# Turning the edge counts inside the first dense graph layer, with the running minimum taken from the masks as they are made

## The chip, the cores and the metric

One core of one Trainium2 chip runs the whole program. The metric is the device time in microseconds (us) of one execution; three executions of the kernel before give a median. Positions in the trace are us from the start of the profiled execution's span.

## What is computed

Four graph networks run one after the other on 3125 nodes with 64 features and 100000 edges; each is added to its input and normalized. The second and third are attention layers of one head whose logit depends on source and target only through two numbers:

```
h = x @ W;  al = h @ a_src;  ar = h @ a_dst
logit = leaky_relu(al[src] + ar[dst], 0.2)
alpha = segment_softmax(logit, dst)
out   = segment_sum(alpha[:, None] * h[src], dst)
```

The second network has five such layers, with a self-loop for every node: four with a Gelu behind each, and a fifth on the concatenated features. The third network is a sixth layer without self-loops. The fourth network works edge by edge, on edges sorted by source.

## The kernel before, in words

Nodes are padded to NS = 3200, in NB = 25 blocks of P = 128. The six layers are computed densely: for every source node a row over all 3200 targets holds how many edges run between the two, and the softmax weights are multiplied with that count.

**The counts.** The first network leaves running totals of edges in HBM (`totals`, 25 x 128 x 3200 floats). `turn_counts` (L1407) makes counts of them. It runs over 25 source blocks. SP loads a slab of totals for two blocks at a time (L1436, 3.2 MB) into one of two slab buffers; VectorE takes the difference of neighbouring totals (L1478, L1479) into one of two step buffers (`dn.xt` and `dn.v`); PE turns it by 25 transposes (L1458); ScalarE copies the result out of PSUM in seven pieces into one of two count buffers (L1468); VectorE makes a mask of it, 1e30 where no edge is, in bf16 (L1486, buffers in `dn.u`), and adds the self-loops to the count (L1489). SP stores count and mask to HBM (L1440, L1441: 1.6 and 0.8 MB). In VectorE's program the difference of block b stands ahead of the mask of block b - 1; in SP's program the slab for block b (b even) stands behind the stores of block b - 2, which wait until that block's mask and self-loops are done.

**A layer.** `gat_layer` (L1492) projects the nodes (PE, L1537), copies the two logit columns `al` and `ar` (VectorE, L1609, L1610), and then takes for each target the lowest mask - al over all sources: 25 masks are loaded (L1523) into six buffers, and VectorE folds them into `low` (`dn.v`), first by L1615 and then by L1618. PE turns `low` (L1545), a few small steps give the columns u and v, which are spread over all partitions (L1552 to L1639). Then a loop over 25 source blocks: VectorE pairs u and v (L1646), ScalarE takes the exponential (L1593), VectorE multiplies with the count (L1659; loaded by L1527 into three buffers), PE sums (L1567). The first four layers end with a division and Gelu into `dn.xt` (L1665, L1666, L1601), the fifth and sixth with a turn back to rows (L1578, L1670). `turn_nodes` (L1364) puts the nodes into `dn.xt` before the first and the sixth layer.

**The scatter.** The records of all edges, sorted by source, are held back in HBM and are put in their places by GpSimd: 34 batches of 23 indirect transfers (L1401). They are dealt out over seven phases by `SHARES`: six batches in `turn_counts`, then five in each of the first four layers and four in the fifth and sixth. At the start of each phase SP loads the records and places of its batches (L1391, L1392); GpSimd waits for them, issues all, waits from the third batch on for the batch two before, and at the end for the last two.

Every phase ends with a barrier of all engines.

Of the kernel before, what the change touches and what calls it, by code (L numbers as in the profile page):

```python
# [1338 lines left out]
SHARES = [range(0, 6), range(6, 11), range(11, 16), range(16, 21), range(21, 26), range(26, 30), range(30, 34)]  # L1339
# [67 lines left out]
def turn_counts(nc, st, dn, totals, edge_counts, absent, held, batches):  # L1407

    slab = [dn.tiles[:, 3 + 2 * k:5 + 2 * k, :].rearrange("p a c -> p (a c)").rearrange("p (b s) -> p b s", s=2 * P)
            for k in range(2)]
    step = [tile.rearrange("p (b s) -> p b s", s=P) for tile in (dn.xt, dn.v)]
    whole_count = [dn.tiles[:, 7 + k, :] for k in range(2)]
    gone = [dn.u[:, k * (NS // 2):(k + 1) * (NS // 2)].bitcast(mybir.dt.bfloat16) for k in range(2)]
    names = ["slab_in0", "slab_in1", "stepped", "turned", "copied", "marked", "looped", "kept0", "kept1", "gone_kept0",
             "gone_kept1", "held_in"]
    with phase(nc, *names) as (block, sems):  # L1420
        (slab_in0, slab_in1, stepped, turned, copied, marked, looped, kept0, kept1, gone_kept0, gone_kept1,
         held_in) = sems
        slab_in, kept, gone_kept = [slab_in0, slab_in1], [kept0, kept1], [gone_kept0, gone_kept1]
        n_chunks = len(CHUNKS)
        by_source = totals.rearrange("b p s -> p b s")

        @block.sync
        def _(sp):
            held.load(sp, batches, held_in)
            for b in range(NB + 1):  # L1430
                if b < NB:
                    if b % 2 == 0:
                        n, wide = b // 2, min(2 * P, NS - b * P)
                        if n >= 2:
                            sp.wait_ge(stepped, 2 * (b - 2))
                        sp.dma_start(slab[n % 2][:, :, 0:wide], by_source[:, :, b * P:b * P + wide]).then_inc(slab_in[n % 2], 16)  # L1436
                if b >= 1:
                    g = b - 1
                    sp.wait_ge(looped, g + 1)
                    sp.dma_start(edge_counts[g], whole_count[g % 2]).then_inc(kept[g % 2], 16)  # L1440
                    sp.dma_start(absent[g], gone[g % 2]).then_inc(gone_kept[g % 2], 16)  # L1441
            for k in range(2):
                sp.wait_ge(kept[k], 16 * len(range(k, NB, 2)))
                sp.wait_ge(gone_kept[k], 16 * len(range(k, NB, 2)))

        @block.gpsimd
        def _(pool):
            held.scatter(pool, batches, held_in)

        @block.tensor  # L1450
        def _(pe):
            for b in range(NB):
                pe.wait_ge(stepped, 2 * (b + 1))
                for c, n in CHUNKS:
                    if b >= 1:
                        pe.wait_ge(copied, n_chunks * (b - 1) + c + 1)
                    for k in range(n // P):
                        m = pe.transpose(dn.ps[:, c, k * P:(k + 1) * P], step[b % 2][:, 4 * c + k, :], st.ident[:, :])  # L1458
                    m.then_inc(turned, 1)

        @block.scalar
        def _(act):
            for b in range(NB):
                if b >= 2:
                    act.wait_ge(kept[b % 2], 16 * (b // 2))
                for c, n in CHUNKS:
                    act.wait_ge(turned, n_chunks * b + c + 1)
                    act.activation(whole_count[b % 2][:, 512 * c:512 * c + n], dn.ps[:, c, 0:n], ACT.Identity).then_inc(copied, 1)  # L1468

        @block.vector  # L1470
        def _(dve):
            for b in range(NB + 1):
                if b < NB:
                    n, mine = b // 2, slice((b % 2) * P, (b % 2 + 1) * P)
                    dve.wait_ge(slab_in[n % 2], 16 * (n // 2 + 1))
                    if b >= 2:
                        dve.wait_ge(turned, n_chunks * (b - 1))
                    dve.tensor_copy(step[b % 2][:, 0, :], slab[n % 2][:, 0, mine]).then_inc(stepped, 1)  # L1478
                    dve.tensor_tensor(step[b % 2][:, 1:NB, :], slab[n % 2][:, 1:NB, mine], slab[n % 2][:, 0:NB - 1, mine],  # L1479
                                      ALU.subtract).then_inc(stepped, 1)  # L1480
                if b >= 1:
                    g = b - 1
                    dve.wait_ge(copied, n_chunks * (g + 1))
                    if g >= 2:
                        dve.wait_ge(gone_kept[g % 2], 16 * (g // 2))
                    dve.tensor_scalar(gone[g % 2], whole_count[g % 2], 0.0, BIG, ALU.is_equal, ALU.mult).then_inc(marked, 1)  # L1486
                    dve.wait_ge(marked, g + 1)
# [421 lines left out]
```

## Time and profile before

| | |
|---|---|
| device time, three executions | 9862.11, 9874.79, 9880.99 us, median 9874.79 us |
| the profiled execution | 9890.97 us, its span 9889.2 us |
| busy share of the span | PE 69%, VectorE 78%, ScalarE 48%, GpSimd 65% |
| turning the counts | from 6008.9 us, 391.6 us |
| first dense layer with the turn of the nodes | from 6400.6 us, 333.8 us |
| second, third, fourth layer | 328.0, 328.1, 327.1 us |
| fifth layer | from 7717.6 us, 307.2 us |

In the trace PE is TensorE, DVE is VectorE, ACT is ScalarE, POOL is GpSimd, SP is SyncE, whose queue issues the plain transfers. In a timeline a row has its start, its length, engine, line, operation, output and input, how many instructions are merged in it, and in brackets how long the engine had been idle before and what released it.

### The profile page before, as it was taken

The page shows a single profiled execution, that of the slowest core. Times are in us where ns is not written, and L with a number is a line of the kernel's source. Part 1 is how long each engine was busy: PE and PEld are TensorE (multiplying, and loading weights), DVE is VectorE, ACT ScalarE, POOL GpSimd, SP SyncE. Part 2 cuts the span into 40 slices and gives each one's busy share as a digit, 9 for nine tenths or more (in the row PEclk, how much of TensorE's full clock was granted, in tenths as well). Part 3 has the DMA queues.
Part 4 walks back from the last instruction along what each step waited for, and adds up shares of the span by engine and source line. Part 5 has one row for each costly group of instructions (what it writes and reads, how often), then busy time and mean ns, then how long its engine had stood idle before and what let it go on. Part 6 is the DMA issues. An engine that isn't in the chain of part 4 may idle for free. (4 is left out here: it accounts for less than half of the span.)

```text
span 9889.2 us, 169619 instructions
## 1 busy us (share of the span) xinstructions
PE 6787.5 (69%) x35186; PEld 4696.2 (47%) x35186; DVE 7751.8 (78%) x22195; ACT 4776.4 (48%) x9303; POOL 6421.5 (65%) x5433
## 2 busy tenths in 40 slices
PE   2776638888748888857888871354465446899996
PEld 1554425555435555435555541221122222899996
DVE  7776649999849999948999973398889888566664
ACT  0221127777727777737888861222232223344442
POOL 0777756666637666636666646298889866566664
PEclk9999999999969999969999985677788678555555
DMA  3111126666756666756666685764556454332234
GB/s 100 25 26 25 26 63 164 164 163 162 144 75 163 163 164 163 152 79 160 173 177 174 175 126 187 274 211 174 193 179 213 170 191 147 62 59 59 58 59 38
DMA packets 1664726, 1305.76 MB, mean 132 GB/s; under 512 B 1393011, under 2 KB 1462851, under 8 KB 1639939
## 3 DMA queue, kind: packets, MB, share of 16 engines
q1 hardware_dynamic: 1459266, 1025.41, 34.0%
q0 software_dynamic: 173568, 269.81, 16.7%
q10 hardware_dynamic: 31680, 8.12, 0.4%
q8 instruction: 84, 1.38, 0.1%
q14 instruction: 128, 1.04, 0.0%
HBM read 767.45 MB, written 535.24 MB: 132 GB/s over the span
## 5 line engine op out<-in xcount | busy, mean ns | idle before, releaser
L1080 POOL DMA_INDIRECT got<-table_conv,rec x2880 | 2771.0, 962 | 1469.0 <-issue 1201.0
L1401 POOL DMA_INDIRECT edges_by_src<-held_meta,held_place x782 | 1819.3, 2326 | 547.0 <-DMA held_place<-held_slots 310.7
L1101 PE MATMUL ps_count<-hot_src,hot 128*128 128x500 f16 (+1 forms) x6720 | 1622.4, 372 | 427.8 <-DVE snap L1222 421.9
L704 POOL DMA_INDIRECT got<-table_heads,rec x880 | 876.0, 995 | 548.3 <-DMA rec<-edges_by_src 294.1
L1185 ACT ACTIVATE hot_src<-distance,ones 128x1500 f16<-128x1500 f32 (+1 forms) x720 | 1173.0, 1629 | 24.6
L333 POOL DMA_INDIRECT edges_by_dst<-send,slots x782 | 857.2, 1096 | 480.7 <-DVE send L514 242.9
L1101 PEld LDWEIGHTS ps_count<-hot_src,hot 128*128 128x128 f16 x6720 | 639.2, 109 | 981.5 <-issue 650.4
L1567 PE MATMUL ps_dense<-dense_tiles,table_nodes 128*65 128x512 f32 (+1 forms) x2100 | 848.9, 557 | 252.2 <-DVE dense_tiles L1659 252.2
L1204 DVE TENSOR_SCALAR hot_src<-column,rec 128x1000 f16<-128x1000 f16 (+3 forms) x2160 | 1009.8, 474 | 0.0
L1222 DVE TENSOR_TENSOR snap<-snap,ps_count 128x1000 f32<-128x1000 f32 (+1 forms) x720 | 904.1, 1256 | 111.1 <-DMA edge_totals<-snap 110.4
L1178 ACT ACTIVATE distance<-column,rec 128x1000 f32<-128x1000 f16 (+1 forms) x720 | 848.2, 1178 | 0.0
L1146 PEld LDWEIGHTS ps_sum<-wval,hot 128*128 128x128 f32 x5760 | 734.2, 196 | 204.0 <-DVE wval L1270 125.8
L1146 PE MATMUL ps_sum<-wval,hot 128*128 128x66 f32 (+1 forms) x5760 | 785.6, 280 | 6.0 <-DVE wval L1270 6.0
L1593 ACT ACTIVATE dense_tiles<-dense_tiles,al 128x3200 f32<-128x3200 f32 x150 | 444.3, 2962 | 591.9 <-DVE dense_tiles L1646 591.9
L381 ACT ACTIVATE lo_t<-ps_lo 128x128 f32<-128x128 f32 x782 | 217.0, 278 | 965.9 <-PE ps_lo L363 965.9
L1161 ACT ACTIVATE turned<-ps_turn 128x256 f32<-128x256 f32 x720 | 276.7, 384 | 819.9 <-PE ps_turn L1128 786.8
L1567 PEld LDWEIGHTS ps_dense<-dense_tiles,table_nodes 128*65 128x65 f32 x2100 | 280.7, 139 | 820.4 <-issue 610.1
L370 PE MATMUL ps_look<-taken,lo_t 128*128 128x25 f32 x1564 | 463.2, 384 | 283.3 <-issue 283.3
L370 PEld LDWEIGHTS ps_look<-taken,lo_t 128*128 128x128 f32 x1564 | 390.9, 310 | 501.3 <-issue 500.8
L1112 PE MATMUL ps_top<-ident,top 128*128 128x128 f32 x1200 | 273.4, 294 | 405.7 <-DVE diff L1299 373.2
L1646 DVE SCALAR_TENSOR_TENSOR dense_tiles<-dense_tiles,al 128x3200 f32<-128x3200 f32 x150 | 531.3, 3545 | 7.2 <-PE ps_dense L1567 7.0
L1180 ACT ACTIVATE distance<-column,rec 128x500 f32<-128x500 f16 (+1 forms) x720 | 526.7, 731 | 0.0
(274 smaller groups left out, 15965.4 us busy)
## 6 DMA issues: line engine op xcount, KB each, us to landing
edge_totals<-snap SPq DMA_DIRECT2D x480, 500.0 KB
dense_tiles<-edge_counts SPq DMA_DIRECT2D x150, 1600.0 KB
edge_totals<-snap SPq DMA_DIRECT2D x240, 600.0 KB
dense_tiles<-edges_absent SPq DMA_DIRECT2D x150, 800.0 KB
attr<-edges_by_dst SPq DMA_DIRECT2D x720, 64.0 KB
got<-table_conv,rec POOLq DMA_INDIRECT x2880
edge_counts<-dense_tiles SPq DMA_DIRECT2D x25, 1600.0 KB
dense_tiles<-edge_totals SPq DMA_DIRECT2D x12, 3200.0 KB
```

Of the source, the lines that this page charges most:

```text
L333: pool.indirect_dma_start(records_dst, bass.IndirectOffsetOnAxis(ap=slots[0][0:part, at:at + 1], axis=0), send[0:part, n % 3, c, :], None) ...
L370: pe.matmul(ps_look[:, (c - 1) % 2, 0:NB], lo_t[:, (c - 1) % 2, :], taken[:, (c - 1) % 2, :], start=True, stop=True).then_inc(looked, 1)
L704: pool.indirect_dma_start(got[:, slot, t, :], None, table, bass.IndirectOffsetOnAxis(ap=rec[:, slot, t, 0:1].bitcast(I32), axis=0),).then_ ...
L1080: pool.indirect_dma_start(got[:, slot, t, :], None, table, bass.IndirectOffsetOnAxis(ap=rec[:, slot, t, 0:1].bitcast(I32), axis=0),).then_ ...
L1101: m = pe.matmul(ps_count[:, n, 0:size], hot16[:, sl, :], hot_src[:, sl % 2, t, at:at + size], start=t == 0, stop=t == G - 1)
L1146: m = pe.matmul(ps_sum[:, 0:VW], hot[:, sl, :], wval[:, sl % 2, t, :, :].rearrange("p h c -> p (h c)"), start=t == 0, stop=t == G - 1)
L1178: act.activation(distance[:, half:half + width], column[:, :], ACT.Square, scale=-1.0, bias=rec[:, sl, G - 1, 3:4]).then_inc(s["distance_r ...
L1185: act.activation(hot_src[:, sl % 2, G - 2:G, :].rearrange("p t s -> p (t s)")[:, width - half:2 * width], distance[:, :], ACT.Relu, scale= ...
L1204: return dve.tensor_scalar(hot_src[:, one % 2, t, 0:upto], column[:, 0:upto], rec[:, one, t, 3:4], None, ALU.is_equal)
L1222: dve.tensor_tensor(snap[:, three, :].rearrange("p (n c) -> p n c", n=banks), snap[:, (three - 1) % RING, :].rearrange("p (n c) -> p n c", ...
L1401: pool.indirect_dma_start(self.table, bass.IndirectOffsetOnAxis(ap=self.place[0:part, c:c + 1], axis=0), self.meta[0:part, c, :], None).th ...
L1567: m = pe.matmul(dn.ps[0:D + 1, c, 0:n], st.table[:, b, 0:D + 1], dn.pair[:, b % SLOTS, 512 * c:512 * c + n], start=b == 0, stop=b == NB - 1)
```

## The change

`turn_counts` is gone as a phase. `gat_layer` takes `totals`, given for the first layer only, and then turns the counts itself, between its projection and its minimum; `turn_nodes` runs before that. Inside, the difference has one buffer, `dn.u`, in place of two; the masks are made in `st.q` and `st.skip`; and the running minimum is taken by VectorE from a block's mask right after that block's self-loops are added, so that this layer loads no masks (they are still stored, for the later layers). The two count buffers and the two slabs stay where they were. `SHARES` has six entries: ten batches in the first layer, five in each of the second to fifth, four in the sixth.

```diff
-SHARES = [range(0, 6), range(6, 11), range(11, 16), range(16, 21), range(21, 26), range(26, 30), range(30, 34)]
+SHARES = [range(0, 10), range(10, 15), range(15, 20), range(20, 25), range(25, 30), range(30, 34)]
...
-    step = [tile.rearrange("p (b s) -> p b s", s=P) for tile in (dn.xt, dn.v)]
+    stride = dn.u.rearrange("p (b s) -> p b s", s=P)
     whole_count = [dn.tiles[:, 7 + k, :] for k in range(2)]
-    gone = [dn.u[:, k * (NS // 2):(k + 1) * (NS // 2)].bitcast(mybir.dt.bfloat16) for k in range(2)]
+    gone = [tile.rearrange("p b c -> p (b c)").bitcast(mybir.dt.bfloat16) for tile in (st.q, st.skip)]
...
         @block.sync
         def _(sp):
             held.load(sp, batches, held_in)
+            if totals is not None:
+                by_source = totals.rearrange("b p s -> p b s")
+                for b in range(NB + 1):
+                    if b < NB and b % 2 == 0:
                         n, wide = b // 2, min(2 * P, NS - b * P)
                         if n >= 2:
                             sp.wait_ge(stepped, 2 * (b - 2))
                         sp.dma_start(slab[n % 2][:, :, 0:wide], by_source[:, :, b * P:b * P + wide]).then_inc(slab_in[n % 2], 16)
                     if b >= 1:
+                        g = b - 1
+                        sp.wait_ge(owned, g + 1)
+                        sp.dma_start(edge_counts[g], whole_count[g % 2]).then_inc(kept[g % 2], 16)
+                        sp.dma_start(absent[g], gone[g % 2]).then_inc(gone_kept[g % 2], 16)
+                for k in range(2):
+                    sp.wait_ge(kept[k], 16 * len(range(k, NB, 2)))
+                    sp.wait_ge(gone_kept[k], 16 * len(range(k, NB, 2)))
+                sp.wait_ge(stepped, 2 * NB)
+            else:
+                for b in range(NB):
+                    if b >= MASKS:
+                        sp.wait_ge(lowered, b - MASKS + 1)
+                    sp.dma_start(masks[b % MASKS], absent[b]).then_inc(mask_in[b % MASKS], 16)
...
+            if totals is not None:
+                for b in range(NB):
+                    pe.wait_ge(stepped, 2 * (b + 1))
+                    for c, n in CHUNKS:
                         if b >= 1:
+                            pe.wait_ge(copied, len(CHUNKS) * (b - 1) + c + 1)
+                        for k in range(n // P):
+                            m = pe.transpose(dn.ps[:, c, k * P:(k + 1) * P], stride[:, 4 * c + k, :], st.ident[:, :])
+                        m.then_inc(turned, 1)
+                pe.wait_ge(copied, len(CHUNKS) * NB)
...
+            if totals is not None:
+                for b in range(NB + 1):
+                    if b < NB:
+                        n, mine = b // 2, slice((b % 2) * P, (b % 2 + 1) * P)
+                        dve.wait_ge(slab_in[n % 2], 16 * (n // 2 + 1))
+                        if b >= 1:
+                            dve.wait_ge(turned, len(CHUNKS) * b)
+                        else:
+                            dve.wait_ge(projected, len(PROJ))
+                        dve.tensor_copy(stride[:, 0, :], slab[n % 2][:, 0, mine]).then_inc(stepped, 1)
+                        dve.tensor_tensor(stride[:, 1:NB, :], slab[n % 2][:, 1:NB, mine], slab[n % 2][:, 0:NB - 1, mine],
+                                          ALU.subtract).then_inc(stepped, 1)
+                    if b >= 1:
+                        g = b - 1
+                        dve.wait_ge(copied, len(CHUNKS) * (g + 1))
+                        if g >= 2:
+                            dve.wait_ge(gone_kept[g % 2], 16 * (g // 2))
+                        dve.tensor_scalar(gone[g % 2], whole_count[g % 2], 0.0, BIG, ALU.is_equal, ALU.mult).then_inc(marked, 1)
+                        dve.wait_ge(marked, g + 1)
+                        own = whole_count[g % 2][:, g * P:(g + 1) * P]
+                        dve.tensor_tensor(own, own, st.ident[:, :], ALU.add).then_inc(owned, 1)
+                        if g == 0:
+                            dve.tensor_scalar(low[:, :], gone[0], dn.al[:, 0:1], None, ALU.subtract).then_inc(lowered, 1)
+                        else:
+                            dve.wait_ge(lowered, g)
+                            dve.scalar_tensor_tensor(low[:, :], gone[g % 2], dn.al[:, g:g + 1], low[:, :],
+                                                     ALU.subtract, ALU.min).then_inc(lowered, 1)
...
-            turn_counts(nc, st, dn, totals, edge_counts, absent, held, SHARES[0])
...
-                gat_layer(nc, st, dn, edge_counts, absent, dn.w[kind], k_rows, l < 5, l < 4, held, SHARES[l + 1])
+                gat_layer(nc, st, dn, edge_counts, absent, dn.w[kind], k_rows, l < 5, l < 4, held, SHARES[l], totals if l == 0 else None)
```

ScalarE's copies of the turned blocks are the same as before, and stand behind its copies of the projection.

## Rows read from the trace of the kernel before

**Rows 1.** Stretches: length, busy us (count) by engine, PE clock, DMA share, GB/s.
```profile
6008.90:6400.50 391.60, 104.16 (x625) 98.28 (x625) 138.23 (x100) 86.76 (x175) 193.28 (x138) 0.61 0.76 263
6400.60:6407.20 6.60, 5.24 (x25) 5.03 (x25) 0.00 (x0) 3.75 (x7) 0.00 (x0) 0.63 0.00 0
6407.30:6507.00 99.70, 9.51 (x50) 9.35 (x50) 88.28 (x34) 2.02 (x4) 87.49 (x31) 0.51 0.73 258
6507.00:6523.40 16.40, 12.27 (x75) 11.81 (x75) 9.43 (x22) 4.92 (x8) 12.44 (x14) 0.77 0.03 3
```

**Rows 2.** Timeline of one interval of the turning loop, VectorE and one GpSimd row.
```profile
6113.19 0.23 DVE L1478 COPY dense_tiles<-dense_tiles 128x128 f32<-128x128 f32 x1 [18.51 <-DMA dense_tiles<-edge_totals]
...
6114.42 4.12 POOL L1401 DMA_INDIRECT edges_by_src<-held_meta,held_place  x1 [0.30 <-issue]
...
6118.46 0.29 DVE L1489 TENSOR_TENSOR dense_tiles<-dense_tiles,ident 128x128 f32<-128x128 f32 x1
...
6122.95 1.83 DVE L1486 TENSOR_SCALAR dense_tiles<-dense_tiles 128x3200 bf16<-128x3200 f32 x1 [0.80 <-ACT dense_tiles L1468]
```

**Rows 3.** Timeline of SP's queue: the phase's first load, second and third slab.
```profile
6008.89 0.34 SPq L1391 DMA_DIRECT2D held_meta<-held_records  x1
...
6034.68 0.91 SPq L1436 DMA_DIRECT2D dense_tiles<-edge_totals  x1
...
6064.86 0.90 SPq L1436 DMA_DIRECT2D dense_tiles<-edge_totals  x1
```

**Rows 4.** Timeline of VectorE: first, second, third and ninth slab seen.
```profile
6022.45 0.31 DVE L1478 COPY dense_tiles<-dense_tiles 128x128 f32<-128x128 f32 x1 [14.44 <-DMA dense_tiles<-edge_totals]
...
6052.24 0.23 DVE L1478 COPY dense_tiles<-dense_tiles 128x128 f32<-128x128 f32 x1 [18.43 <-DMA dense_tiles<-edge_totals]
...
6082.87 0.23 DVE L1478 COPY dense_tiles<-dense_tiles 128x128 f32<-128x128 f32 x1 [18.87 <-DMA dense_tiles<-edge_totals]
...
6265.45 0.23 DVE L1478 COPY dense_tiles<-dense_tiles 128x128 f32<-128x128 f32 x1 [18.03 <-DMA dense_tiles<-edge_totals]
```

**Rows 5.** Timeline of VectorE: first and last row of the minimum.
```profile
6417.16 2.10 DVE L1615 TENSOR_SCALAR dense_tiles<-dense_tiles,al 128x3200 f32<-128x3200 bf16 x1
...
6477.86 29.14 DVE L1618 SCALAR_TENSOR_TENSOR dense_tiles<-dense_tiles,al 128x3200 f32<-128x3200 bf16 x8
```

**Rows 6.** Groups by line in the first layer: count, busy us, mean ns, idle.
```profile
L1618 DVE SCALAR_TENSOR_TENSOR dense_tiles<-dense_tiles,al 128x3200 f32<-128x3200 bf16 x24 | 85.2, 3551 | 2.5
```

**Rows 7.** Timeline of the first layer's end.
```profile
6689.47 6.88 DVE L1659 SCALAR_TENSOR_TENSOR dense_tiles<-dense_tiles 128x3200 f32<-128x3200 f32 x2
...
6697.49 0.95 POOL L1401 DMA_INDIRECT edges_by_src<-held_meta,held_place  x1 [0.30 <-issue]
...
6721.50 0.96 POOL L1401 DMA_INDIRECT edges_by_src<-held_meta,held_place  x1 [0.30 <-issue]
...
6733.53 0.40 ACT L1601 ACTIVATE dense_tiles<-dense_tiles,bias_column 64x128 f32<-64x128 f32 x1 [0.46 <-DVE dense_tiles L1666]
```

**Rows 8.** Timeline of the last, half slab of the turning loop.
```profile
6381.15 0.23 DVE L1478 COPY dense_tiles<-dense_tiles 128x128 f32<-128x128 f32 x1 [14.33 <-DMA dense_tiles<-edge_totals]
...
6384.70 4.73 PE L1458 MATMUL ps_dense<-ident,dense_tiles 128*128 128x128 f32 x25 [17.57 <-DVE dense_tiles L1479]
...
6390.21 1.83 DVE L1486 TENSOR_SCALAR dense_tiles<-dense_tiles 128x3200 bf16<-128x3200 f32 x1 [3.50 <-ACT dense_tiles L1468]
```

**Rows 9.** The scatter's line in the turning phase: ns min/median/max, first and last start.
```profile
L1401 POOL DMA_INDIRECT edges_by_src<-held_meta,held_place x138: 954/958/4918, 6012.9 to 6245.6; - x138
```

**Rows 10.** Timeline of the fifth layer's end.
```profile
7990.54 3.10 POOL L1401 DMA_INDIRECT edges_by_src<-held_meta,held_place  x1 [0.30 <-issue]
...
8003.05 6.88 DVE L1659 SCALAR_TENSOR_TENSOR dense_tiles<-dense_tiles 128x3200 f32<-128x3200 f32 x2
...
8025.19 1.28 ACT L1749 ACT_TABLE_LOAD   x1 [4.44 <-PEq L71]
```

**Rows 11.** Transfers of the layers: SP's loads of places, KB, us to landing.
```profile
held_place<-held_slots SPq DMA_DIRECT2D x4, 57.5 KB, 3.0
```

More of the change, by code:

```diff
@@ L1404, in scatter @@
             pool.wait_ge(self.scattered[batch % 2], 16 * SC * (batch // 2 + 1))
-def turn_counts(nc, st, dn, totals, edge_counts, absent, held, batches):
-    slab = [dn.tiles[:, 3 + 2 * k:5 + 2 * k, :].rearrange("p a c -> p (a c)").rearrange("p (b s) -> p b s", s=2 * P)
-            for k in range(2)]
-    step = [tile.rearrange("p (b s) -> p b s", s=P) for tile in (dn.xt, dn.v)]
-    whole_count = [dn.tiles[:, 7 + k, :] for k in range(2)]
-    gone = [dn.u[:, k * (NS // 2):(k + 1) * (NS // 2)].bitcast(mybir.dt.bfloat16) for k in range(2)]
[L1418 to L1487, printed above, removed]
-                    own = whole_count[g % 2][:, g * P:(g + 1) * P]
-                    dve.tensor_tensor(own, own, st.ident[:, :], ALU.add).then_inc(looped, 1)
@@ L1492, in gat_layer @@
-def gat_layer(nc, st, dn, edge_counts, absent, weights, k_rows, loops, to_columns, held, batches):
+def gat_layer(nc, st, dn, edge_counts, absent, weights, k_rows, loops, to_columns, held, batches, totals=None):
     low, out = dn.v, dn.u
@@ L1501, in gat_layer @@
     masks = [dn.pair[:, k // 2, (k % 2) * (NS // 2):(k % 2 + 1) * (NS // 2)].bitcast(mybir.dt.bfloat16) for k in range(MASKS)]
+    slab = [dn.tiles[:, 3 + 2 * k:5 + 2 * k, :].rearrange("p a c -> p (a c)").rearrange("p (b s) -> p b s", s=2 * P)
+            for k in range(2)]
+    stride = dn.u.rearrange("p (b s) -> p b s", s=P)
+    whole_count = [dn.tiles[:, 7 + k, :] for k in range(2)]
+    gone = [tile.rearrange("p b c -> p (b c)").bitcast(mybir.dt.bfloat16) for tile in (st.q, st.skip)]
     names = (["mask_in%d" % k for k in range(MASKS)] + ["count_in%d" % k for k in range(SLOTS)] +
@@ L1504, in gat_layer @@
               "v_spread", "u_copied", "v_copied", "looped", "paired", "exped", "weighted", "used", "out_copied",
-              "spread", "scaled", "done", "held_in"])
+              "spread", "scaled", "done", "held_in", "slab_in0", "slab_in1", "stepped", "turned", "copied", "marked", "owned",
+             "kept0", "kept1", "gone_kept0", "gone_kept1"])
     with phase(nc, *names) as (block, sems):
@@ L1508, in gat_layer @@
         (projected, logits_copied, h_copied, lowered, low_turned, step, columns_ready, u_spread, v_spread, u_copied,
-         v_copied, looped, paired, exped, weighted, used, out_copied, spread, scaled, done, held_in) = sems[MASKS + SLOTS:]
+         v_copied, looped, paired, exped, weighted, used, out_copied, spread, scaled, done, held_in, slab_in0, slab_in1, stepped, turned, copied, marked, owned,
+         kept0, kept1, gone_kept0, gone_kept1) = sems[MASKS + SLOTS:]
+        slab_in, kept, gone_kept = [slab_in0, slab_in1], [kept0, kept1], [gone_kept0, gone_kept1]
         def projection(blocks, lo, n):
@@ L1587, in _ @@
                                ACT.Identity).then_inc(h_copied, 1)
+            if totals is not None:
+                for b in range(NB):
+                    if b >= 2:
+                        act.wait_ge(kept[b % 2], 16 * (b // 2))
+                    for c, n in CHUNKS:
+                        act.wait_ge(turned, len(CHUNKS) * b + c + 1)
+                        act.activation(whole_count[b % 2][:, 512 * c:512 * c + n], dn.ps[:, c, 0:n], ACT.Identity).then_inc(copied, 1)
             for c, n in CHUNKS:
```

13 lines of the change are left out of this document (8 added, 5 removed).

## The prediction

> **What bounds the kernel now.** I read the table of stages first [rows 1]: the change lives in the stretch from 6008.9 (the counts are turned) over 6400.6 (the nodes are turned) and 6407.3 (first dense layer) on, and in the fifth layer. While the counts are turned no computing engine is full: VectorE is busy 138 of 392 us, the DMA engines 0.76 of the time. One interval (one slab, two source blocks) shows why [rows 2]. The slab is seen at T = 6113.19, after 18.5 us of VectorE waiting for it. The block before is marked and gets its own edges by T+5.56; the second block's difference ends at T+8.96 (the mark's start less its wait of 0.80); the first block is marked and owned by T+11.9. Only then does SP issue that block's two stores and the next slab. The queue and VectorE's first copy of each slab give the same [rows 3, 4]: a slab seen at 6052.24, the next one issued at 6064.86, 12.6 us on, and seen at 6082.87, 18.0 us after its issue. The slab issued at 6034.68 was seen after 17.6 us. So an interval is 12.6 us of work up to the issue and about 17.8 us in which the DMA engines alone decide: 30.4 us.
>
> The first layer then takes its running minimum over 25 masks: one instruction of 2.10 us and 24 of 3.55 [rows 5, 6]. VectorE is busy 88.3 of these 99.7 us [rows 1]: it is the bound there. GpSimd's scatter runs beside all this and ends no stage: in the first layer its last issue is at 6721.50, and ScalarE works until 6733.93 [rows 7].
>
> **What is compared.** The minimum goes into the turning loop, and the projection under the first slab's flight. So I compare one stretch, from the first load of the turning phase (6008.89, rows 3) to the end of the minimum (6477.86 + 29.14 = 6507.00, rows 5): 498.1 us now.
>
> **The same stretch after.**
> (a) Turning the nodes comes ahead of the counts, unchanged: 6.6 us [rows 1].
> (b) Phase start to first slab seen: 6008.89 to 6022.45, 13.6 us [rows 3, 4]. The projection takes 10 us (6407.3 to the minimum's first instruction at 6417.16, rows 1, 5) and lies under it; with the slab there at once it would cost those 10. Held records of ten batches instead of six stand ahead of the slab in SP's queue, by the sizes in the code 230 KB more; at the 263 GB/s of the stretch [rows 1] 0.9 us.
> (c) Twelve intervals, now 6022.45 to 6381.15, 358.7 us [rows 4, 8]. VectorE's new order in one: difference of the first block (3.5), mark and own of the block before (to T+5.56), its **minimum** (3.55), difference of the second block (3.5), mark and own of the first (2.15); SP issues; then the first block's minimum. The single difference buffer makes the second difference wait for PE's 25 transposes of the first. On the last slab these start at T+3.55 and take 4.73, so they end at T+8.28 [rows 8], ahead of VectorE, which is free at T+9.1. This covers the wait, by 0.8 us only; without the cover it costs what PE is late. The wait of 0.80 us for ScalarE [rows 2] vanishes: on the last slab the copies are there at T+9.06 [rows 8], and they are wanted at T+12.5. I take 0.7 for it. One of the two minima thus stands ahead of the issue: 3.55 - 0.7 = 2.85 us. The other lies in the 17.8 us in which VectorE waits. Behind the later issue the earlier store has had more time to drain: the slab with no other block's store ahead took 17.6 us and not 18.0, so 0 to 0.4 us comes back; I take 0.2. Each interval grows by 2.65 us, 31.8 in all. Bounds: 0, if the DMA engines have just so much queued that they cover it (0.76 of their time is against that), and 2 x 3.55 - 0.7 = 6.4 with both minima exposed. The scatter now lasts through all the intervals; before, its last issue is at 6245.6 [rows 9]. The eight intervals to 6265.45 take 243.0 us, 30.4 each; the four after it 115.7 [rows 4, 8], and the last slab is half a slab and some 4 us quicker, so 29.9 each. Four intervals and a half at 0.5: 2.2 us. Sum 392.7.
> (d) After the last slab is seen: difference, mark and own to T+5.55, then block 23's minimum fills the 3.50 us that VectorE now waits [rows 8]; mark and own of block 24 end at T+11.2, its minimum at T+14.8.
> (e) 6.6 + 13.6 + 0.9 + 392.7 + 14.8 = 428.6 us against 498.1: **gain 69.5 us.** The 25 loads of masks go too; they were hidden. SP then waits for the last stores and issues three loads of counts. Now it is 8.1 us from the last own (6392.4) to the phase's end at 6400.5 [rows 1, 8], so the counts are asked for at about T+19.5 and come 6 us later (1.6 MB at 263 GB/s); they are wanted after the 16.4 us of the middle stretch [rows 1], beyond T+31. Hidden.
>
> **The scatter.** An issue takes 0.96 us with VectorE idle and 4.12 beside its long instructions, and 0.30 lies between [rows 2, 7]. Now 138 issues take 233 us [rows 9], 18 in an interval. After: VectorE idles 33.1 - 18.4 = 14.7 us, 11 to 12 issues, and its 18.4 busy us hold four of 4.4: 16. With eight before the first slab and three at the tail that is 8 + 12 x 16 + 3 = 203 of 230; 14 more fit the 16.4 us of the middle stretch [rows 1] and the rest the next 50 us. No cost. The stages from the minimum's end on held 84 issues (115 less 31, rows 1), so the scatter is the bound only with fewer than 146 done before.
> Here a rule of the Trainium skill speaks against the change (SBUF — State Buffer, "Who interferes with whom"): a VectorE instruction with two inputs in SBUF contends with a GpSimd instruction that reads SBUF, and the one that starts later is fully blocked. By that rule the moved minimum blocks the scatter for up to 25 x 3.55 us more inside the loop. The rows agree (0.96 against 4.12 us). At its worst it is rival 3.
>
> **The fifth layer** gets five batches for four. Its 92nd issue starts at 7990.54 [rows 10]. In the first layer the pace changes from 3.4 to 1.26 us at 6697.49, 1.1 us after the last weighting ends (6689.47 + 6.88, rows 7); here the last weighting ends at 8009.93 [rows 10], so the pace changes at 8011. (8011 - 7990.5)/3.43 is 6 issues; the other 17 take 21.4 us: the 115th starts at 8032.5 and ends at 8033.5. Its landing isn't shown; I bound it by 0 and by the 3.0 us of a small load [rows 11], and take 2.4. With 0.9 us to the next phase's first instruction that is 8036.8 instead of 8025.19 [rows 10]: **loss 11.6 us** (9 to 14). Layers two to four keep five batches, layer six keeps four.
>
> **Sum:** -69.5 + 11.6 = -57.9 us. The profiled execution took 9891.0 (span 9889.2) and would take 9833. The median of the three runs, 9874.8, less 57.9 is **9817**.
>
> **Rivals.**
> 1. The DMA engines hide the first minimum too. For it: an earlier store does overlap the work. Against: a slab takes 17.6 us after its issue even with less queued. 31.8 less: 9785. Chance 0.08.
> 2. Both minima are exposed: for instance the slab lands while the second still runs. Each interval grows by 6.4 us, 76.8 in all, 45.0 more than forecast: 9862, within 0.2% of now. Against: VectorE waits 18.5 us per interval [rows 2]. Chance 0.05. Between this and the forecast: PE's transposes end 1 to 2 us late per interval, as PE stood idle before them and its granted clock is low here (0.61 of full on average, rows 1): 12 to 24 us more, 9829 to 9841, chance 0.14.
> 3. **Slower:** the scatter becomes the bound of the first layer, behind ScalarE's last instruction. Mechanism: it advances once per long VectorE instruction, four times an interval, as in the minimum now (31 issues beside 25 instructions, rows 1, 6). Then 4 x 12 + 8 + 3 = 59 are done instead of 146; 87 x 1.26 = 110 us, less 9 of slack at the layer's end, 101 in all: 9918. It decides from about 94 done, 7 per interval: (146 - 94) x 1.26 - 9 = 57. Against: the free issues in each gap. Chance 0.02.
> 4. The change doesn't do what it says: a wait keeps the minimum behind the whole loop, and only the projection (10) and one drain (8) are saved. With the fifth layer's 11.6 that is 9868. The code has no such wait. Chance 0.02.
> The forecast, between 9806 (no loss in the fifth layer) and 9829, has 0.67, and 0.02 stays for what I don't see.
>
> **How the numbers follow.** The range goes from 9792, between forecast and rival 1, to 9844, past the late transposes; outside lie rivals 1 to 4 and the unseen, 0.19. A measurement can tell about 0.2% (20 us) from no change, so anything below 9855 is faster: 0.67 + 0.08 + 0.14 + 0.01 = 0.90. Same: rivals 2 and 4, 0.07. Slower: rival 3 and half of the unseen, 0.03.
>
> **What would show it.** Slabs seen 33.0 to 33.5 us apart; the next slab issued 15.5 us after one is seen; the second difference at T+9.1 with no wait for PE; the minimum's end 429 us after the nodes begin to be turned; 15 to 17 scatter issues per interval and the last one well ahead of the first layer's end; in the fifth layer GpSimd as the last engine, with VectorE idle some 12 us before the next phase. I am wrong if the intervals stay near 30.5 us or pass 35, or if the fifth layer keeps its length.

## The result and the profile after

| | before | after |
|---|---|---|
| median | 9877.89 us (9862.11 to 9887.07) | 9763.94 us (9736.19 to 9799.61) |
| profiled execution (span) | 9890.97 us (9889.2) | 9752.53 us (9750.7) |

The ratio is 0.9885, 95% interval 0.9866 to 0.9903: 114 us less, where 58 were forecast, and below the range. The table of stages of the kernel after, with columns as in [rows 1]; its last row is the loop of the fourth network:

```profile
6002.90:6009.30 6.40, 5.07 (x25) 4.83 (x25) 0.00 (x0) 3.64 (x7) 0.00 (x0) 0.65 0.00 1
6009.40:6427.70 418.30, 134.17 (x675) 127.13 (x675) 223.70 (x134) 92.91 (x179) 353.87 (x196) 0.61 0.70 244
7637.70:7957.60 319.90, 168.63 (x500) 72.68 (x500) 271.64 (x108) 84.15 (x44) 278.47 (x115) 0.78 0.55 194
8373.40:9656.00 1282.60, 1242.08 (x7040) 1225.94 (x7040) 905.68 (x2863) 635.28 (x1761) 859.64 (x880) 0.62 0.36 61
```

The same loop in the kernel before:

```profile
8439.00:9794.00 1355.00, 1319.86 (x7040) 1308.68 (x7040) 906.76 (x2863) 627.98 (x1761) 876.00 (x880) 0.58 0.34 58
```

Put side by side by the barriers, the profiled difference of 138 us is: turning and first layer 725.7 to 651.9 us, 74 less; fifth layer 307.2 to 320.5, 13 more; and the loop of the fourth network **1356.1 to 1283.1, 73 less**. The other phases, the first network's among them, differ by a few us (its third loop by 5). The profiled execution of the kernel before is slower than each of the four behind its median; the medians lie 114 us apart, so that with the same 61 us from the stages some 50 us are left for everything else, this loop above all (an estimate). No line of that loop is in the change. Its two rows say what it waits for: TensorE is busy for 97% of it both times, with the same 7040 matmuls, and the granted clock is 0.58 and 0.62. Busy time times clock is 766 and 770: the same work, at another mean of the two levels (1.2 and 2.4 GHz). By these means TensorE was at the full level for about 220 us of the loop before and for about 310 after.

One interval of the turning loop after, the timeline (compare [rows 2]):

```profile
6285.20 0.29 DVE L1579 COPY dense_tiles<-dense_tiles 128x128 f32<-128x128 f32 x1 [14.47 <-DMA dense_tiles<-edge_totals]
...
6290.68 3.54 DVE L1595 SCALAR_TENSOR_TENSOR dense_tiles<-skip_nodes,al,dense_tiles 128x3200 f32<-128x3200 bf16 x1
...
6290.86 4.20 POOL L1401 DMA_INDIRECT edges_by_src<-held_meta,held_place  x1 [0.30 <-issue]
...
6294.51 3.35 DVE L1580 TENSOR_TENSOR dense_tiles<-dense_tiles 128x3072 f32<-128x3072 f32 x1
...
6299.84 3.55 DVE L1595 SCALAR_TENSOR_TENSOR dense_tiles<-q_nodes,al,dense_tiles 128x3200 f32<-128x3200 bf16 x1
...
6300.79 0.93 SPq L1450 DMA_DIRECT2D dense_tiles<-edge_totals  x1
...
6318.42 0.26 DVE L1579 COPY dense_tiles<-dense_tiles 128x128 f32<-128x128 f32 x1 [15.03 <-DMA dense_tiles<-edge_totals]
```

The slab is seen at T, the minimum of the block before runs from T+5.5, the second difference's large instruction from T+9.3, the next slab is issued at T+15.6, and it is seen at T+33.2. The second minimum lies in the wait. First and last slab seen, and the end of the last minimum (compare [rows 4, 5]):

```profile
6023.45 0.23 DVE L1579 COPY dense_tiles<-dense_tiles 128x128 f32<-128x128 f32 x1 [4.10 <-issue]
...
6412.82 0.31 DVE L1579 COPY dense_tiles<-dense_tiles 128x128 f32<-128x128 f32 x1 [10.65 <-DMA dense_tiles<-edge_totals]
...
6424.08 3.55 DVE L1595 SCALAR_TENSOR_TENSOR dense_tiles<-q_nodes,al,dense_tiles 128x3200 f32<-128x3200 bf16 x1
```

The scatter's line in the first layer, and the end of the fifth (compare [rows 9, 10]):

```profile
L1401 POOL DMA_INDIRECT edges_by_src<-held_meta,held_place x230: 954/958/5482, 6014.4 to 6517.0; - x115
```

```profile
7941.25 2.48 DVE L1655 COPY acc_nodes<-ps_dense 128x455 f32<-128x455 f32 x4 [11.93 <-PE ps_dense L1529]
...
7953.19 0.96 POOL L1401 DMA_INDIRECT edges_by_src<-held_meta,held_place  x1 [0.30 <-issue]
...
7958.37 0.19 DVE L1682 TENSOR_SCALAR inv<-acc_nodes 128x25 f32<-128x25 f32 x1 [14.64 <-PEq L71]
```

VectorE is done at 7943.7 and then idle for 14.6 us; GpSimd issues until 7954.2.

### The profile page after: what moved, and what is told of

Read it like the earlier page. It is cut to its first block and busy times, and to the rows that moved or that the text cites. A ratio compares the mean times of both kernels' runs of the same rounds, so it can differ in the third digit from the quotient of the medians.

```text
span 9750.7 us, 169544 instructions
## 1 busy us (share of the span) xinstructions
PE 6735.2 (69%) x35186; PEld 4636.3 (48%) x35186; DVE 7748.6 (79%) x22195; ACT 4784.7 (49%) x9303; POOL 6403.7 (66%) x5433
## 6 DMA issues: line engine op xcount, KB each, us to landing
dense_tiles<-edge_totals SPq DMA_DIRECT2D x12, 3200.0 KB, 17.1
```

## The experiments

Two questions: do the terms of the sum hold one by one, and what moved the fourth network's loop? "Loop" is that loop, from barrier to barrier, in the profiled execution of a run, one of several: the executions of the change alone spread over 63 us, so a loop time is read together with the ratio, which stands for all of them. Ratios are to the kernel before in the same session, since its median moved between 9874 and 9906 us from one session to another.

### A pause ahead of the fourth network

Into the kernel before (first run) and the one after (second):

```diff
+        with phase(nc, "paused") as (block, (paused,)):
+            @block.vector
+            def _(dve):
+                for k in range(1):
+                    dve.memset(st.acc[:, :, :], 0.0).then_inc(paused, 1)
+                    dve.wait_ge(paused, k + 1)
```

> The kernel before with one more phase ahead of the fourth network: VectorE sets the accumulator to zero once (about 2 us and a barrier). Everything up to there is as before. Theory A (the loop of the fourth network falls into a pattern of TensorE's granted clock that depends on how the loop meets the clock's steps, not on the edits of the change): the loop's stretch, 1356.1 us in the trace of before, moves by tens of us either way, and the executions scatter more than the 25 us of the four of before. Theory B (something that the change edits makes that loop faster): the stretch stays within 10 us of 1356 and the total is 3 to 4 us above before's.

Ratio 1.0005 (0.9996 to 1.0015), loop 1348.8 us.

> The changed kernel with the same pause of about 3 us ahead of the fourth network. Theory A: the loop's stretch, 1283.1 us in the trace of after, lands anywhere from 1260 to 1360 us. Theory B: it stays within 10 us or so of 1283, and total within 5 us of after's. Both: everything up to the pause is as in after, the first layer 645.4 us, the fifth 320.5.

Ratio 0.9940 (0.9923 to 0.9956), loop 1351.1. A pause of 3 us takes half of the gain away: the change's loop went from 1283 to 1351, while the kernel before stayed where it was. Theory B falls, as the edits are all still there. Theory A had a range that holds the 1351, but it expected the kernel before to move too, and it doesn't say why the four executions with the pause lie together (9820 to 9848).

### Eleven batches in the first layer, four in the fifth

```diff
-SHARES = [range(0, 10), range(10, 15), range(15, 20), range(20, 25), range(25, 30), range(30, 34)]
+SHARES = [range(0, 11), range(11, 16), range(16, 21), range(21, 26), range(26, 30), range(30, 34)]
```

> The changed kernel with eleven source batches in the first layer and four in the fifth (five again in the second to fourth, four in the sixth). By the prediction's model the first layer does not change (645 us; the scatter there ends some 20 us later than 508 us after its start, far ahead of its end) and the fifth layer goes from 320.5 back to 307.2 us: 13 us less. Rival: the eleventh batch makes the first layer longer by up to 23 issues of 1.26 us, 29 us, and nothing is won. Theory A adds a scatter of tens of us in the fourth network; theory B leaves it at 1283.

First layer 645.6 us, fifth 306.7; ratio 0.9876 (0.9854 to 0.9897), loop 1327.6 in the slowest of its four executions (9752 to 9805). The fifth batch in the fifth layer costs 13 to 14 us, an eleventh in the first nothing.

### The minimum apart

The counts are turned inside the layer, but the minimum's lines are taken out of the turning loop, and masks are loaded and folded behind it as in the other layers:

```diff
-                        if g == 0:
-                            dve.tensor_scalar(low[:, :], gone[0], dn.al[:, 0:1], None, ALU.subtract).then_inc(lowered, 1)
...
-            for b in range(NB if totals is None else 0):
+            for b in range(NB):
                 dve.wait_ge(mask_in[b % MASKS], 16 * (b // MASKS + 1))
```

> The changed kernel with the counts turned inside the first layer, but the minimum taken afterwards from the masks loaded again, as in the other layers. By the model the intervals of the turning loop shrink from 32.7 to 30.1 us or so (the single difference buffer costs nothing), 31 us less over twelve, but 25 loads and 88 us of minimum come behind: the first layer ends 50 to 60 us later than after's 645.4 (about 700 us). If instead the minimum in the loop were hidden wholly, it would be 80 to 90 us later. Theory A: the fourth network lands anywhere; theory B, if it is the shape of the first layer that matters, 1356, if it is the shares, 1283.

First layer **743.0 us**, 98 more and not 50 to 60; ratio 1.0033 (1.0022 to 1.0045), loop 1345.4. The eleven full intervals stayed at 32.7 us in the mean. The timeline of one shows why:

```profile
6140.85 0.45 DVE L1578 COPY dense_tiles<-dense_tiles 128x128 f32<-128x128 f32 x1 [18.32 <-DMA dense_tiles<-edge_totals]
...
6149.09 0.23 DVE L1578 COPY dense_tiles<-dense_tiles 128x128 f32<-128x128 f32 x1 [2.67 <-PE ps_dense L1489]
...
6155.51 0.92 SPq L1450 DMA_DIRECT2D dense_tiles<-edge_totals  x1
```

Without a minimum the second difference starts here at T+8.2 (VectorE waited 2.67 us for PE's transposes), and the slab is issued at T+14.7; over the intervals the two are T+7.9 to T+9.4 and T+14.3 to T+15.8. With the minimum the second difference's first copy starts at T+8.9 to T+9.3, and the slab is issued at T+15.3 to T+15.7. So the single buffer and the first minimum cover each other: either alone costs almost what both cost.

### Two difference buffers, then the minima late as well

```diff
-    stride = dn.u.rearrange("p (b s) -> p b s", s=P)
+    stride = [tile.rearrange("p (b s) -> p b s", s=P) for tile in (dn.u, dn.xt)]
```

and, in the second kernel, the minima of two blocks behind the even one:

```diff
-                        if g == 0:
...
+                        for e in ([] if g % 2 else [0] if g == 0 else [g - 1, g]):
+                            if e == 0:
+                                dve.tensor_scalar(low[:, :], gone[0], dn.al[:, 0:1], None, ALU.subtract).then_inc(lowered, 1)
+                            else:
+                                dve.wait_ge(lowered, e)
+                                dve.scalar_tensor_tensor(low[:, :], gone[e % 2], dn.al[:, e:e + 1], low[:, :],
+                                                         ALU.subtract, ALU.min).then_inc(lowered, 1)
```

In both, the second buffer (`dn.xt`) overwrites turned nodes that a later layer still reads. They leave out what would keep these safe, and compute something else; the instructions and transfers are the same in number and size.

> The changed kernel with two difference buffers again (dn.u and dn.xt), the minimum where the change has it. If the interval is set by the minimum of the block before, which stands ahead of the second difference in VectorE's program, nothing changes: interval 32.7 us, next slab issued 15.4 us after one is seen, first layer 645. If it is the single buffer alone that holds the second difference back (the minimum apart had 15.3 us too, without any minimum in the loop), the issue comes at 12.7 us and the intervals fall to 30.3.

First layer 642.8 us, in a single execution; from the second interval on the slab is issued at T+15.4, the minimum in the way as before. Loop 1272.4.

> Two difference buffers, and the minima of two blocks taken together after the second of them is marked and owned, in the time in which VectorE waits for the slab. If each of the two (single buffer, minimum ahead of the second difference) holds the second difference back to 9.1 us by itself, only this kernel loses both: next slab issued at 12.7 us, intervals 30.3 us, first layer 645.4 less 12 x 2.5 = 615 us. Rival: the two minima, 7.1 us, delay something else and the interval stays above 32.

First layer **615.3 us**, loop 1266.2, ratio 0.9885 (0.9869 to 0.9902). Both holds are gone, and the 30 us come:

```profile
6142.95 0.23 DVE L1579 COPY dense_tiles<-dense_tiles 128x128 f32<-128x128 f32 x1 [11.70 <-DMA dense_tiles<-edge_totals]
...
6154.32 3.55 DVE L1596 SCALAR_TENSOR_TENSOR dense_tiles<-skip_nodes,al,dense_tiles 128x3200 f32<-128x3200 bf16 x1
...
6155.30 0.91 SPq L1450 DMA_DIRECT2D dense_tiles<-edge_totals  x1
...
6157.90 3.55 DVE L1596 SCALAR_TENSOR_TENSOR dense_tiles<-q_nodes,al,dense_tiles 128x3200 f32<-128x3200 bf16 x1
...
6172.59 0.23 DVE L1579 COPY dense_tiles<-dense_tiles 128x128 f32<-128x128 f32 x1 [11.13 <-DMA dense_tiles<-edge_totals]
```

Issue at T+12.4, next slab at T+29.6, and both minima lie in the wait, which still leaves 11 us idle. The total doesn't show the 30 us: its ratio is the change's, with executions from 9705 (the profiled one) to 9771 us. They are read from the stage alone.

### Empty instructions ahead of the fourth network

The pauses had moved VectorE's instructions as well as the time. So I moved only them, in the phase that builds the weights (n empty instructions; the kernel's other lines unchanged):

```diff
+            for _ in range(n):
+                dve.engine_nop()
```

> The kernel before with five empty instructions on VectorE in the phase that builds the dense weights (some 0.2 us). In the four traces of this change that differ in the fourth network, VectorE issues 1476 (before), 1449 (after), 1449 (eleven batches), 1473 (minimum apart), 1482 and 1455 (the pauses) instructions between the end of the third network-one loop and the fourth network's loop; only the two with 1449 fall below a loop time of 1330 us. Theory C: what matters is where VectorE's instructions of that loop stand in memory, modulo 16; 1476 + 5 = 1481 stands like 1449 (both 9), so the fourth network's loop falls from about 1350 to about 1300 us and the total by some 50 us. Theory A (chance of how loop and clock meet in each execution): no difference beyond the spread of 20 us.

Ratio 0.9998 (0.9988 to 1.0007), loop 1356.8: nothing. Theory C misses here.

> The changed kernel with six empty instructions on VectorE at the same place, so that VectorE's loop stands as in the run with the pause (1455) but without its 3 us. Theory C: the fourth network's loop rises from about 1300 to about 1345 us, the total by some 45 us. Theory A: the loop stays at about 1300 in the median. Everything ahead of it: first layer 645, fifth 320.

Ratio **0.9940** (0.9924 to 0.9957), loop **1341.6**, first layer 644.1, fifth 320.5. Six empty instructions on VectorE take 58 us of the fourth network's gain (in the profiled executions), and leave the gain of the stages: by the medians 62 us, where the stages give 61.

> The changed kernel as it is, once more, beside the next two. Its executions and its trace give the median and the spread of the fourth network's loop for this placement of instructions: both theories say about 1300 us (1265 to 1330) and a total some 110 us below before's.

Ratio 0.9862 (0.9845 to 0.9878), loop 1293.4: the change itself repeats.

> The changed kernel with 256 empty instructions on VectorE where the run with six had six. Theory C (six moved VectorE's loop to a worse place, modulo some power of two up to 256): the loop stands as in the change again and takes about 1300 us in the median; the total is after's and 5 to 15 us for the empty instructions. Theory D (any displacement against the rest of the program, or the presence of the empty instructions, costs the fast pattern): about 1342, the total 45 us above after's and the empty instructions' time.

Ratio 0.9934 (0.9914 to 0.9953), loop 1340.8. The phase with the empty instructions grew from 4.7 to 11.7 us. Not restored: the rule modulo a power of two falls, with a correction that follows at the run with one.

> The kernel before with 229 empty instructions on VectorE, so that VectorE's loop of the fourth network stands as in the change modulo 256 (1476 + 229 = 1449 + 256). Theory C with VectorE alone: the loop falls from 1350 to about 1300 us, the total by 40 us less the instructions' time. If another engine's placement counts as well, it stays at about 1350.

Ratio 0.9992 (0.9982 to 1.0002), loop 1330.5. With 6 us of empty instructions in it, that is some 15 us off the loop and no more.

> The changed kernel with one empty instruction on VectorE ahead of the turning. If any displacement of VectorE's instructions loses the fast fourth network, it takes 1340 us and the ratio to before is 0.994; if small displacements keep it (the kernels with 1448 and 1449 instructions are both fast), 1270 to 1330 us and 0.986 to 0.988.

Ratio 0.9902 (0.9886 to 0.9919), between the two outcomes; loop 1275.3, in the fastest of its four executions (9783, the others 9803 to 9818). That looks as if one were tolerated, but the trace shows that nothing was added: the first empty instruction stands where the change has a branch, and carries its wait.

Counted as in the forecasts, between the first network's last loop and the fourth network's, VectorE issues 1449 instructions in the change, and 1449 with one empty instruction; it is 1454 with six, 1480 with 32 and 1704 with 256, always one fewer than was meant (the kernel before has 1476, 1480 with five and 1704 with 229). So this run is a near repeat of the change, and its interval overlaps the change's first (0.9866 to 0.9903).

The runs with 32 and with 256 are displaced by 31 and 255, one short of a multiple of 32 and 256; that the kernels at 1448, also one short, are fast (two buffers, above, and the version below) still speaks against a rule modulo such a number.

> The changed kernel with 32 empty instructions on VectorE. Displacements of 6 and of 256 gave 1341 us. A rule modulo 32 or less that the 256 missed for another reason would give 1300; the theory that the fast placement is a rare one gives 1340 and 0.994.

Ratio 0.9936 (0.9919 to 0.9953), loop 1357.7: 32 are not.

For TensorE and ScalarE, semaphore increments in their queues at the same place:

```diff
+        @block.tensor
+        def _(other):
+            for _ in range(6):
+                other.sem_inc(idle, 1)
```

> The changed kernel with six semaphore increments on TensorE's queue, at the same place as the empty instructions of VectorE before. If only VectorE's placement counts, the fourth network keeps its 1270 to 1330 us (ratio 0.986 to 0.988); if the fast state needs all engines as they stand in the change, 1340 us (0.994).

Ratio 0.9906 (0.9883 to 0.9929), loop 1301.9. The loop is in the fast range, the ratio between the two outcomes, and its interval touches that of six on VectorE (0.9924 to 0.9957).

> The same with six semaphore increments on ScalarE. Same two outcomes: 1270 to 1330 us and 0.986 to 0.988 if ScalarE's placement doesn't matter, 1340 us and 0.994 if it does.

Ratio 0.9872 (0.9855 to 0.9888), loop 1265.7. On ScalarE the fast loop stays; on TensorE it stays in the trace, with the doubt that the ratio leaves. The windows of the loop with six empty instructions on VectorE, with 32, with six on TensorE and with six on ScalarE, columns as in [rows 1]:

```profile
8384.20:9725.40 1341.20, 1307.92 (x7040) 1296.57 (x7040) 909.19 (x2863) 628.83 (x1761) 876.39 (x880) 0.59 0.34 59
```

```profile
8398.70:9756.00 1357.30, 1319.90 (x7040) 1308.99 (x7040) 908.04 (x2863) 627.19 (x1761) 874.80 (x880) 0.58 0.35 58
```

```profile
8409.30:9710.80 1301.50, 1254.34 (x7040) 1238.76 (x7040) 907.00 (x2863) 634.47 (x1761) 861.97 (x880) 0.62 0.36 60
```

```profile
8416.70:9682.00 1265.30, 1220.56 (x7040) 1203.26 (x7040) 906.23 (x2863) 637.69 (x1761) 858.22 (x880) 0.64 0.37 62
```

In all of them VectorE's own work is the same 906 to 909 us. What moves is TensorE's busy time, with the granted clock: 0.58 and 0.59 in the slow ones, 0.62 and 0.64 in the fast ones. How the clock acts is seen in the timeline of VectorE: in the kernel before,

```profile
9102.68 0.19 DVE L925 TENSOR_TENSOR diff<-logit,ps_max 128x32 f32<-128x32 f32 x1 [1.30 <-PE ps_max L773]
...
9109.40 0.19 DVE L925 TENSOR_TENSOR diff<-logit,ps_max 128x32 f32<-128x32 f32 x1 [1.30 <-PE ps_max L773]
```

one group of edges takes 6.72 us, while TensorE is at the low level, and VectorE waits 1.30 us for it; in the kernel after there are more groups like the second of these,

```profile
9017.86 0.19 DVE L925 TENSOR_TENSOR diff<-logit,ps_max 128x32 f32<-128x32 f32 x1 [1.30 <-PE ps_max L773]
...
9023.09 0.19 DVE L925 TENSOR_TENSOR diff<-logit,ps_max 128x32 f32<-128x32 f32 x1
```

5.23 us after the one before, without a wait, as the clock rose to the full level between the two (at 9021.3). At the low level a group takes 6.72 us in the kernel after too (9011.14 to 9017.86). How often VectorE waited there for TensorE, first in the kernel before and then after (in all, times, longest):

```profile
DVE diff L925 <- PE ps_max L773: 196.7, 172, 1.4
DVE diff L925 <- PE ps_max L773: 148.6, 130, 1.4
```

of 220 groups each. And its waits ahead of L839 that the profile gives no reason for, in the same order:

```profile
DVE hot L839 <- issue: 25.4, 53, 0.5
DVE hot L839 <- issue: 26.4, 53, 0.5
```

These come at the same places, once in four groups, in the slow kernels and the fast. So the loop itself does the same in both; what differs is how long it is granted the full level.

### A version that beats both

A second difference buffer of its own, allocated for the first layer only; the minima late, as above; and each slab asked for one interval earlier:

```diff
+                load_slab(0)
+                load_slab(2)
                 for b in range(NB + 1):
-                    if b < NB and b % 2 == 0:
...
                     if b >= 1:
...
                         sp.dma_start(absent[g], gone[g % 2]).then_inc(gone_kept[g % 2], 16)
+                        if g % 2 == 0 and g + 4 < NB:
+                            load_slab(g + 4)
```

> The changed kernel with a second difference buffer of its own, the two minima after the second block is owned, and each slab asked for one interval earlier (the third slab right after the first pair's stores). The DMA engines then have work all the time: 8.0 MB at the 320 GB/s that a slab and its stores reach gives 25 us per interval, VectorE's 18.4 us lie under it. Twelve intervals save 12 x 7.7 = 92 us against 32.7. The scatter gets only 9 or 10 issues per interval, so some 20 of the 230 are left after the layer's work, 26 us less 9 of slack: the first layer takes about 570 us, with GpSimd as the last engine, against 645. Rival: slabs that run beside the stores slow each other and the interval stays at 30.

Ratio **0.9811** (0.9795 to 0.9828), median 9682.74 us, loop 1280.3. The first layer takes 564.9 us. The turning loop and the time behind the layer's work, in which only GpSimd is busy:

```profile
6005.70:6284.40 278.70, 126.38 (x675) 119.47 (x675) 225.82 (x134) 83.89 (x179) 245.15 (x95) 0.67 1.01 370
6510.00:6569.90 59.90, 0.00 (x0) 0.00 (x0) 0.00 (x0) 0.00 (x0) 41.60 (x44) 0.50 0.03 2
```

The intervals are about 20 us in the mean (18.9 to 22.9 after the first) and not 25: the transfers ran at 370 GB/s against 263 in [rows 1], with the DMA engines full. The scatter became the bound, with 95 issues in the loop and 44 left when the layer's work was done. That is rival 3 of the prediction, in another kernel, though with 5 to 8 issues per interval and not four. Here VectorE was busy 226 of 279 us, and an issue took 2.6 us in the mean (245.15 over 95), against 0.96 with VectorE idle. The Trainium skill's rule (SBUF — State Buffer, "Who interferes with whom") is that a VectorE instruction with two inputs in SBUF contends with a GpSimd instruction that reads SBUF, and that the lock is exclusive; the trace agrees with it, as the 4.20 us issue beside the change's minimum did.

With nine batches in the first layer and five in the sixth:

```diff
+SHARES = [range(0, 9), range(9, 14), range(14, 19), range(19, 24), range(24, 29), range(29, 34)]
```

> The kernel with the slabs asked for ahead (first layer 564.9 us, of which GpSimd alone works for the last 60), with nine batches in the first layer and five in the sixth. 23 issues of 1.26 us fewer behind the first layer's work: 29 us less there, about 536 us. The sixth layer goes from 310 to some 323 us, as the fifth did with its fifth batch: 13 us more. Net 16 us less than with ten batches. Rival: the issues that remain are those beside VectorE, so that the first layer ends only some 10 us earlier and nothing is won.

First layer 536.3 us, sixth 330.5; ratio 0.9781 (0.9760 to 0.9802), median **9667.94 us**, loop 1270.1. An issue behind a layer's work costs 1.24 us (28.6 over 23), and the sixth layer paid 20 us and not 13 for its fifth batch.

## Why the prediction was wrong

**The step that failed** is the sum itself: "-69.5 + 11.6 = -57.9 us", taken off the whole execution as if every other phase kept its time. The fourth network's loop did not: in the profiled executions it gave 73 us. The change issues 27 fewer instructions on VectorE ahead of that loop (1476 before, 1449 after), and the loop's time goes with that count. With more instructions on VectorE again (1454 with six empty ones, 1480 with 32, 1455 with the pause) the change's ratio was 0.9940, 0.9936 and 0.9940, where 0.9941 was forecast (9817 of 9875). At 1449 it was 0.9885, 0.9862, 0.9902, 0.9906, 0.9872 and, with eleven batches, 0.9876. So about half of the measured gain doesn't come from the stages that the change edits. None of the named rivals had this: they all ended inside the dense layers, and it fell to the 0.02 for what wasn't seen. A view that could have warned, the fourth network's row (TensorE 97% busy, clock 0.58), was not read.

**The terms**, by their letters:
- (a) turning the nodes: 6.6 us forecast, 6.5 measured.
- (b) phase start to the first slab seen: 14.5 forecast, 14.1 measured (6009.35 to 6023.45).
- (c) twelve intervals: 392.7 forecast, 389.4 measured (6023.45 to 6412.82). The slab was issued at T+15.1 to T+15.7, and was seen 17.1 to 18.1 us later (13.3 for the last, half one). The size holds. Its cause was only half told: the prediction gave the 2.85 us to the first minimum and called the wait on the single buffer covered, without a size for it. The minimum apart showed that the buffer alone costs nearly the same, so that each covers the other; the forecast for that run, with no cost for the buffer, missed by 40 us.
- (d) after the last slab: 14.8 forecast, 14.8 measured (6424.08 + 3.55 = 6427.63).
- (e) in all 428.6 us forecast; 424.9 measured, from 6002.7 to 6427.63. Gain of the stretch 73 us where 69.5 was forecast.
- The scatter: 15 or 16 issues per interval after the first (16 forecast), its last at 6517.0, 137 us ahead of the layer's end. No cost, as forecast (the last, shorter interval had 13). Rival 3 is out for this kernel.
- The fifth layer: 11.6 us forecast, 13.3 measured; the eleven batches gave it back. The last issue started at 7953.19; what follows, its end and landing and the barrier, took 5.1 us where 1.0, 2.4 and 0.9 were taken.
- Rivals 1 (no growth of the intervals) and 2 (both minima exposed) are out: the eleven full intervals are 32.3 to 33.5 us, the last 29.0. The transposes that end 1 to 2 us late are out too: from the second interval on VectorE waited at most 0.23 us for them. For rival 4 the minimum would stand behind the loop; it doesn't.

**What stays open**: why VectorE's placement decides. Shown is that empty instructions on VectorE alone do it (6, 32 and 256 of them), that six on ScalarE do not, that six on TensorE left the traced loop fast, and that the granted clock goes with it. Over all runs the count of VectorE's instructions ahead of the loop sorts them: every kernel at 1448 or 1449 has a traced loop of 1266 to 1328 us, every other one, at 1454, 1455, 1473, 1476, 1480, 1482 and 1704, one of 1331 to 1358. The kernel before with five and the change with 32 stand at the same 1480, and both have 1357 us. Counts from 1450 to 1453 or below 1448 were not run. That the loop's VectorE instructions are fetched otherwise, and that this shifts the loop against TensorE's clock, was not measured, and VectorE's unexplained waits, the same 53 in both, don't show it; nor was a placement found that makes the kernel before as fast.

## What to carry to other kernels

Before a saving is taken off the total, look for a phase that is bound by TensorE at a clock below full: here its time moved by 5% with edits that don't touch it. Its stage has to be read by itself, before and after. When an instruction is moved to hide in a wait, ask what else holds the same instruction back: two holds that cover each other give nothing until both are gone (32.7 us per interval with either, 30.0 with neither). And where a transfer is the wait, ask for it earlier: here one interval earlier took another 10 us off each interval (30.0 to 20.4), until the scatter became the bound.

## What the runs showed that was not expected

- The time of a loop that TensorE bounds changed with empty instructions on VectorE's queue ahead of it: 1342 (six), 1358 (32) and 1341 us (256), against 1283 and 1293 without. One, which took a branch's place and so added nothing to the count, left it at 1275.
- Repeated executions of one kernel differ there too: the change's totals spread over 63 us, those of before over 25.
- With slabs asked for ahead, the slabs and stores of the turning loop moved 370 GB/s, against 263 when each slab waited for the stores of the block before.
